# Cross attention on one core: two batches share one DRAM line, one SBUF slot, one load and one store

## The chip, the cores and the metric

One core of a Trainium2 chip runs the whole program. The metric is the device time of the program in microseconds, the median of several executions. A separate execution was taken by the hardware profiler; all rows below are from it.

## The reference, cut to what matters

```python
# x: (64, 512, 512) float32, ctx: (64, 77, 512) float32
scores  = einsum('brd,bfd->brf', x, ctx)        # 512 x 77 for each of 64 batches
weights = softmax(scores, axis=-1)
context = einsum('brf,bfd->brd', weights, ctx)
return x + context
```

## The kernel before

The host turns every batch of x so that the model dimension lies on the 128 partitions: a batch is 4 tiles of 128 rows (t) by 4 chunks of 128 model columns (c), 2048 float32 values on each partition. Behind them stand the 77 context rows, turned the same way (4 x 77 = 308 values), and padding up to W = 2368 values. So the input in DRAM is 64 batches of 128 lines of 9472 bytes, and the output 64 batches of 128 lines of 8192 bytes.

SBUF holds a ring of ten slots (`xc_sb`), one batch each. Batch b uses slot b % 10. SyncE (its DMA queue is SPq) issues the loads in order: the first ten at once, batch 0 in five pieces so that its work can start early, and then batch b + 10 as soon as `stored[slot]` says that the store of batch b has landed (`reload`, line 155). The sum x + context is written over x in the slot by VectorE (line 383, one instruction for each chunk c), and the store reads it from there. ScalarE issues the stores (line 343), except for the last two batches, whose four chunks SyncE stores one by one (`store_by_chunk`, line 167, lines of 512 bytes).

The engines run a software pipeline over the batches; in step t TensorE does four things, in this order: it turns the context of batch t - 1 (line 272), multiplies the scores of batch t (line 262, 64 matmuls), turns the probabilities of batch t - 1 (line 282), and multiplies the context of batch t - 2 (line 295). ScalarE takes the exponentials of batch t (line 353), copies the turned tiles, and at the end of step t issues the store of batch t - 2. GpSimd arranges the context columns of batch t + 1 (lines 204 and 205) behind a wait for that batch's load. A float32r copy of each operand and its remainder are multiplied together, which is what the "high" and "low" tiles are for; the change doesn't touch them.

The loops of ten steps are unrolled inside a hardware loop; `Batch` holds index, slot, and the round in which a slot is used, from which the counts of the waits follow. A wait for a DMA is a wait for the full count of 16 that it adds to its semaphore. The page counts 2208 packets under 512 B beside 138 DMA issues, 16 for each, and 8928 packets on the queue of ScalarE's 62 stores, 128 + 16 for each: a packet for each line, and a small one for each of the core's 16 DMA engines, which tells that this engine's 8 of the 128 lines are done. So a transfer has landed when the last of the 16 engines is through its 8 lines.

Of the kernel before, what the change touches and what calls it, by code (L numbers as in the profile page):

```python
# [35 lines left out]
F32 = mybir.dt.float32  # L36
# [11 lines left out]
KEYS = 77  # L48
LINE = 64


class Batch:


    def __init__(self, i, offset):
# [5 lines left out]
        self.offset = offset  # L61


def cross_attention(nc, xcT, outT):
    B, _, T, C, _ = outT.shape
    K, W = KEYS, xcT.shape[2]
    R = T * P
    Z = K - Q
# [8 lines left out]
    with ExitStack() as stack:  # L77
# [10 lines left out]
        xc_sb = [sbuf(f"xc_sb{s}", [P, W]) for s in range(UNROLL)]  # L88
        x_sb = [slot[:, 0:T * R].rearrange("p (t c r) -> p t c r", t=T, c=C) for slot in xc_sb]
        ctxT_sb = [slot[:, T * R:T * R + C * K].rearrange("p (c k) -> p c k", c=C) for slot in xc_sb]  # L90
# [18 lines left out]
        x_loaded = [semaphore(f"x_loaded{s}") for s in range(UNROLL)]  # L109
        first_ctx_loaded = semaphore("first_ctx_loaded")  # L110
        first_loaded = [None] + [semaphore(f"first_loaded{t}") for t in range(1, T)]
        stored = [semaphore(f"stored{s}") for s in range(UNROLL)]
# [22 lines left out]

        def tiles(bank):
            return bank[:, 0:T * K].rearrange("p (t k) -> p t k", t=T)
# [14 lines left out]
        def _(sp):  # L152
            def load(b):
                if b.offset > 0:
                    sp.dma_start(xc_sb[b.slot][:], xcT[b.index]).then_inc(x_loaded[b.slot], DMA)
                    return

                sp.dma_start(xc_sb[0][:, T * R:W], xcT[0, :, T * R:W]).then_inc(first_ctx_loaded, DMA)  # L158
                for t in range(T):
                    rows = slice(t * R, t * R + R)  # L160
                    sp.dma_start(xc_sb[0][:, rows], xcT[0, :, rows]).then_inc(first_loaded[t] if t else x_loaded[0], DMA)  # L161

            def store_by_chunk(b):

                for c in range(C):
                    sp.wait_ge(chunk_added, b.index * C + c + 1)
                    sp.dma_start(outT[b.index, :, :, c], x_sb[b.slot][:, :, c]).then_inc(stored[b.slot], DMA)

            def reload(i, t):
                b = Batch(i, t)  # L170

                sp.wait_ge(stored[b.slot], b.round * DMA)
                load(b)

            for t in range(UNROLL):
# [297 lines left out]
```

## Time and profile before

| | |
|---|---|
| median of 3 runs | 361.76 us (361.75 to 365.01) |
| profiled execution, its own time | 363.69 us |
| its span, first to last instruction | 361.8 us |
| granted TensorE clock, mean | 0.994 |
| busy: TensorE, weight loads, VectorE, ScalarE, GpSimd | 94, 81, 77, 74, 32% of the span |
| DMA | 144.90 MB, 400 GB/s over the span |
| HBM read and written | 77.59 MB, 67.11 MB |

The profiled execution took 1.9 us beyond its span and is 1.9 us above the median. Busy time says little here, since both TensorE and the DMA engines are busy almost all the time; what decides is which of them the other waits for, and when.

### The profile page before, as it was taken

The page shows a single profiled execution, that of the slowest core. Times are in us where ns is not written, and L with a number is a line of the kernel's source. Part 1 is how long each engine was busy: PE and PEld are TensorE (multiplying, and loading weights), DVE is VectorE, ACT ScalarE, POOL GpSimd, SP SyncE. Part 2 cuts the span into 40 slices and gives each one's busy share as a digit, 9 for nine tenths or more (in the row PEclk, how much of TensorE's full clock was granted, in tenths as well). Part 3 has the DMA queues.
Part 4 walks back from the last instruction along what each step waited for, and adds up shares of the span by engine and source line. Part 5 has one row for each costly group of instructions (what it writes and reads, how often), then busy time and mean ns, then how long its engine had stood idle before and what let it go on. Part 6 is the DMA issues. An engine that isn't in the chain of part 4 may idle for free.

```text
span 361.8 us, 13785 instructions
## 1 busy us (share of the span) xinstructions
PE 339.5 (94%) x5132; PEld 294.1 (81%) x5132; DVE 277.4 (77%) x519; ACT 267.7 (74%) x833; POOL 116.7 (32%) x262
## 2 busy tenths in 40 slices
PE   8799999999999999999999999999999989989971
PEld 6688888888888888888888888788788877878850
DVE  1388888888888788888788887877878768786782
ACT  1787778778877887788778777867768767686760
POOL 1432343234323432443244324234233242332410
PEclk9999999999999999999999999999999999999997
DMA  8999999999999999999999999999999999999467
GB/s 263 425 410 423 423 426 420 422 429 425 429 423 429 428 424 431 425 429 424 429 424 431 424 429 422 431 425 425 416 422 419 401 403 392 403 400 383 180 253 203
DMA packets 22958, 144.90 MB, mean 400 GB/s; under 512 B 2208, under 2 KB 6432, under 8 KB 6944
## 3 DMA queue, kind: packets, MB, share of 16 engines
q1 hardware_dynamic: 14016, 79.70, 54.3%
q10 hardware_dynamic: 8928, 65.02, 42.8%
q8 instruction: 9, 0.15, 0.1%
q14 instruction: 5, 0.04, 0.0%
HBM read 77.59 MB, written 67.11 MB: 400 GB/s over the span
## 4 chain that ended last, share of the span: by engine, by line
PE 57%; DMA 34%; ACT 4%; DVE 2%; issue 1%; SPq 1%; ACTq 0%; DVEq 0%
PE scores L262 26%; DMA outT<-xc_sb 20%; PE context L295 19%; DMA xc_sb<-xcT 14%; PE pT_ps L282 7%; PE ctx_ps L272 4%; ACT exps L353 2%; ACT pT L318 2%; DVE xc_sb L383 1%; DVE pT L388 1%; SPq L161 0%; ACT ctx L318 0%; DVEq L77 0%; ACTq L77 0%; SPq L158 0%
## 5 line engine op out<-in xcount | busy, mean ns | idle before, releaser
L318 ACT ACTIVATE pT<-pT_ps 96x512 fp32r<-96x512 f32 (+2 forms) x192 | 113.3, 590 | 72.7 <-PE pT_ps L282 70.4
L383 DVE TENSOR_TENSOR xc_sb<-context,xc_sb 128x512 f32<-128x512 f32 x256 | 164.5, 685 | 0.1
L262 PE MATMUL scores<-xc_sb 128*64 128x77 f32 x4096 | 152.3, 231 | 9.4 <-DMA xc_sb<-xcT 9.4
L262 PEld LDWEIGHTS scores<-xc_sb 128*64 128x64 f32 x4096 | 142.3, 136 | 22.0 <-DMA xc_sb<-xcT 15.1
L219 POOL TENSOR_TENSOR probs<-exps,inv_sum 128x308 f32<-128x308 f32 (+1 forms) x128 | 73.5, 596 | 228.7 <-DVE inv_sum L416 141.1
L295 PE MATMUL context<-pT,ctx 128*128 128x512 f32 x512 | 134.1, 404 | 0.8 <-issue 0.8
L295 PEld LDWEIGHTS context<-pT,ctx 128*128 128x128 f32 x512 | 91.4, 189 | 17.8 <-issue 1.2
L353 ACT ACTIVATE exps<-scores,neg_max 128x77 f32<-128x77 f32 x256 | 78.1, 317 | 7.5 <-DVE neg_max L408 7.5
L408 DVE TENSOR_REDUCE neg_max<-scores 128x4 f32<-128x308 f32 x64 | 30.6, 478 | 67.0 <-PE scores L262 67.0
L318 ACT ACTIVATE ctx<-ctx_ps 128x512 fp32r<-128x512 f32 (+1 forms) x128 | 75.6, 591 | 2.3
L353 ACT ACTIVATION_READ_ACCUMULATOR exps<-scores,neg_max 128x1 f32 x256 | 51.3, 201 | 0.0
L388 DVE TENSOR_TENSOR pT<-pT_ps,pT 77x512 fp32r<-77x512 f32 x64 | 43.3, 677 | 1.1 <-ACT pT L318 1.0
L388 DVE TENSOR_TENSOR ctx<-ctx_ps,ctx 77x512 fp32r<-77x512 f32 x64 | 43.3, 677 | 0.7 <-ACT ctx L318 0.6
L282 PE MATMUL pT_ps<-identity,probs 128*128 128x128 f32 x256 | 41.9, 286 | 2.0 <-DVE pT L388 2.0
L272 PEld LDWEIGHTS ctx_ps<-identity,ctx_cols 128*128 128x128 f32 x256 | 31.7, 140 | 9.4 <-issue 0.9
L272 PE MATMUL ctx_ps<-identity,ctx_cols 128*128 128x128 f32 x256 | 38.6, 273 | 0.7 <-DVE ctx L388 0.7
L282 PEld LDWEIGHTS pT_ps<-identity,probs 128*128 128x128 f32 x256 | 26.8, 140 | 7.7 <-POOL probs L219 1.9
L204 POOL COPY ctx_cols<-xc_sb 128x308 f32<-128x308 f32 x64 | 28.4, 444 | 1.7 <-DMA xc_sb<-xcT 1.7
L205 POOL COPY ctx_cols<-xc_sb 128x180 f32<-128x180 f32 x64 | 21.6, 338 | 0.0
L416 DVE RECIPROCAL inv_sum<-row_sum 128x4 f32<-128x4 f32 x64 | 11.4, 178 | 7.7 <-ACT exps L353 2.7
L244 PE MATMUL context<-ones 128*128 128x512 f32 x12 | 5.2, 614 | 1.5 <-DVE ones L374 1.5
L244 PEld LDWEIGHTS context<-ones 128*128 128x128 f32 x12 | 3.8, 327 | 2.4 <-DVE ones L374 1.5
(11 smaller groups left out, 3.9 us busy)
## 6 DMA issues: line engine op xcount, KB each, us to landing
xc_sb<-xcT SPq DMA_DIRECT2D x63, 1184.0 KB, 14.5
outT<-xc_sb ACTq DMA_DIRECT2D x62, 1024.0 KB, 18.9
outT<-xc_sb SPq DMA_DIRECT2D x8, 256.0 KB, 3.7
xc_sb<-xcT SPq DMA_DIRECT2D x4, 256.0 KB, 3.6
xc_sb<-xcT SPq DMA_DIRECT2D x1, 160.0 KB, 2.4
```

Source lines behind the costliest of these rows:

```text
L204: nc.gpsimd.tensor_copy(cols[:, :, 0:K], source[:])
L205: nc.gpsimd.tensor_copy(cols[:, :, K:K + Z], source[:, :, Q:K]).then_inc(ctx_cols_ready, 1)
L219: last = nc.gpsimd.tensor_tensor(probs[b.parity][:, :, cols], source, scale.to_broadcast(list(source.shape)), ALU.mult)
L262: last = nc.tensor.matmul(tiles(scores[b.parity])[h, t, :], x_sb[b.slot][:, t, c, h], ctxT_sb[b.slot][:, c, :], start=(c == 0), stop=(c == ...
L272: last = nc.tensor.transpose(ctx_ps[:, c * P:(c + 1) * P], ctx_cols[b.parity][:, c, :], identity[:])
L282: last = nc.tensor.transpose(pT_ps[:, t * P:(t + 1) * P], probs[b.parity][:, t, :], identity[:])
L295: last = nc.tensor.matmul(context[c][:], ctx[b.parity][n][:, c * P:(c + 1) * P], pT[b.parity][n][:], start=(n == 0), stop=(n == 1))
L318: return nc.scalar.activation(out, in_, ACT.Copy)
L353: last = nc.scalar.activation(exps[s][:, r, :], tiles(scores[s])[:, r, :], ACT.Exp, bias=neg_max[s][:, r:r + 1], accum_out=row_sum[s][:, r ...
L383: nc.vector.tensor_tensor(x, context[c][:].rearrange("p (t r) -> p t r", t=T), x, ALU.add).then_inc(chunk_added, 1)
L388: return nc.vector.tensor_tensor(out, value, high.bitcast(F32), ALU.subtract)
L408: nc.vector.tensor_reduce(neg_max[b.parity][:], tiles(scores[b.parity]), AX.X, ALU.max, negate=True).then_inc(neg_max_ready, 1)
```

## The change

The batches 2p and 2p + 1 become pair p. In DRAM a line of the input holds x of both batches and then both contexts: 18944 bytes, 32 pairs of 128 lines; a line of the output holds 16384 bytes. SBUF has five slots of two batches (`pair_sb`), the same bytes in total. There is one load and one store for a pair. The load is issued when the store of pair p - 5 has landed; the store is issued in every second step, at the end of step t for odd t, for the batches t - 3 and t - 2, where before each step issued that of batch t - 2. The waits of TensorE and GpSimd for a batch's data become waits for the pair's data. The first pair is loaded in seven pieces: context 0, the four tiles of batch 0, x of batch 1, context 1; the other four slots of the ring follow behind them on SPq. The last two batches are stored by chunk as before. No instruction of a compute engine is added, removed or moved.

```diff
--- before.py
+++ after.py
@@ -46,6 +46,8 @@
 DMA = 16
 WARM = 12
 KEYS = 77
+TILES = 4
+CHUNKS = 4
 LINE = 64
 
 
@@ -59,12 +61,14 @@
         self.parity = offset % 2
         self.round = i + offset // UNROLL
         self.offset = offset
+        self.pair = i * (UNROLL // 2) + offset // 2
 
 
 def cross_attention(nc, xcT, outT):
-    B, _, T, C, _ = outT.shape
-    K, W = KEYS, xcT.shape[2]
+    B, W = 2 * xcT.shape[0], xcT.shape[2] // 2
+    K, T, C = KEYS, TILES, CHUNKS
     R = T * P
+    N = T * R
     Z = K - Q
     assert 2 * Q < K < 3 * Q and K + Z <= P and R == C * P
     assert UNROLL % 2 == 0 and C * R * 4 <= 4 * 2048
@@ -85,9 +89,11 @@
             return stack.enter_context(nc.semaphore(name))
 
 
-        xc_sb = [sbuf(f"xc_sb{s}", [P, W]) for s in range(UNROLL)]
-        x_sb = [slot[:, 0:T * R].rearrange("p (t c r) -> p t c r", t=T, c=C) for slot in xc_sb]
-        ctxT_sb = [slot[:, T * R:T * R + C * K].rearrange("p (c k) -> p c k", c=C) for slot in xc_sb]
+        pair_sb = [sbuf(f"pair_sb{s}", [P, 2 * W]) for s in range(UNROLL // 2)]
+        x_sb = [pair_sb[s // 2][:, s % 2 * N:s % 2 * N + N].rearrange("p (t c r) -> p t c r", t=T, c=C)
+                for s in range(UNROLL)]
+        CTX = [slice(2 * N + n * C * K, 2 * N + n * C * K + C * K) for n in range(2)]
+        ctxT_sb = [pair_sb[s // 2][:, CTX[s % 2]].rearrange("p (c k) -> p c k", c=C) for s in range(UNROLL)]
         identity = sbuf("identity", [P, P])
         ones = sbuf("ones", [P, 512], F32R)
         neg_max = [sbuf(f"neg_max{s}", [P, T]) for s in range(2)]
@@ -106,10 +112,10 @@
         ctx_ps = psum("ctx_ps", [P, 512])
         context = [psum(f"context{c}", [P, R]) for c in range(C)]
 
-        x_loaded = [semaphore(f"x_loaded{s}") for s in range(UNROLL)]
+        pair_loaded = [semaphore(f"pair_loaded{s}") for s in range(UNROLL // 2)]
         first_ctx_loaded = semaphore("first_ctx_loaded")
-        first_loaded = [None] + [semaphore(f"first_loaded{t}") for t in range(1, T)]
-        stored = [semaphore(f"stored{s}") for s in range(UNROLL)]
+        first_loaded = [semaphore(f"first_loaded{t}") for t in range(T)]
+        pair_stored = [semaphore(f"pair_stored{s}") for s in range(UNROLL // 2)]
         identity_zeroed = semaphore("identity_zeroed")
         identity_ready = semaphore("identity_ready")
         pads_zeroed = semaphore("pads_zeroed")
@@ -133,6 +139,9 @@
         context_ready = semaphore("context_ready")
         chunk_added = semaphore("chunk_added")
 
+        def loaded(b):
+            return b.round * DMA + (DMA if b.slot > 1 else 2 * DMA)
+
         def tiles(bank):
             return bank[:, 0:T * K].rearrange("p (t k) -> p t k", t=T)
 
@@ -151,44 +160,43 @@
         @block.sync
         def _(sp):
             def load(b):
-                if b.offset > 0:
-                    sp.dma_start(xc_sb[b.slot][:], xcT[b.index]).then_inc(x_loaded[b.slot], DMA)
-                    return
-
-                sp.dma_start(xc_sb[0][:, T * R:W], xcT[0, :, T * R:W]).then_inc(first_ctx_loaded, DMA)
+                sp.dma_start(pair_sb[b.slot // 2][:], xcT[b.pair]).then_inc(pair_loaded[b.slot // 2], DMA)
+
+            def load_first():
+                sp.dma_start(pair_sb[0][:, CTX[0]], xcT[0, :, CTX[0]]).then_inc(first_ctx_loaded, DMA)
                 for t in range(T):
                     rows = slice(t * R, t * R + R)
-                    sp.dma_start(xc_sb[0][:, rows], xcT[0, :, rows]).then_inc(first_loaded[t] if t else x_loaded[0], DMA)
-
-            def store_by_chunk(b):
-
+                    sp.dma_start(pair_sb[0][:, rows], xcT[0, :, rows]).then_inc(first_loaded[t], DMA)
+                for part in (slice(N, 2 * N), CTX[1]):
+                    sp.dma_start(pair_sb[0][:, part], xcT[0, :, part]).then_inc(pair_loaded[0], DMA)
+
+            def reload(i, t):
+                b = Batch(i, t)
+
+                sp.wait_ge(pair_stored[b.slot // 2], b.round * DMA)
+                load(b)
+
+            load_first()
+            for t in range(2, UNROLL, 2):
+                load(Batch(0, t))
+
+            rounds = B // UNROLL - 1
+            with sp.Fori(0, rounds) as i:
+                for u in range(0, UNROLL, 2):
+                    reload(i, UNROLL + u)
+            for t in range(UNROLL + rounds * UNROLL, B, 2):
+                reload(0, t)
+
+            for t in range(B - 2, B):
+                b = Batch(0, t)
                 for c in range(C):
                     sp.wait_ge(chunk_added, b.index * C + c + 1)
-                    sp.dma_start(outT[b.index, :, :, c], x_sb[b.slot][:, :, c]).then_inc(stored[b.slot], DMA)
-
-            def reload(i, t):
-                b = Batch(i, t)
-
-                sp.wait_ge(stored[b.slot], b.round * DMA)
-                load(b)
-
-            for t in range(UNROLL):
-                load(Batch(0, t))
-
-            rounds = B // UNROLL - 1
-            with sp.Fori(0, rounds) as i:
-                for u in range(UNROLL):
-                    reload(i, UNROLL + u)
-            for t in range(UNROLL + rounds * UNROLL, B):
-                reload(0, t)
-
-            for t in range(B - 2, B):
-                store_by_chunk(Batch(0, t))
-
-            for s in range(UNROLL):
-                by_chunk = s in ((B - 2) % UNROLL, (B - 1) % UNROLL)
-                stores = len(range(s, B, UNROLL)) + (C - 1 if by_chunk else 0)
-                sp.wait_ge(stored[s], stores * DMA)
+                    sp.dma_start(outT[b.pair, :, t % 2, :, c], x_sb[b.slot][:, :, c]).then_inc(
+                        pair_stored[b.slot // 2], DMA)
+
+            for s in range(UNROLL // 2):
+                last = s == (B - 1) % UNROLL // 2
+                sp.wait_ge(pair_stored[s], (len(range(2 * s, B, UNROLL)) + (2 * C - 1 if last else 0)) * DMA)
 
         @block.gpsimd
         def _(pool):
@@ -223,7 +231,7 @@
             def step(i, t):
 
                 b = Batch(i, t + 1)
-                pool.wait_ge(x_loaded[b.slot], b.round * DMA + DMA)
+                pool.wait_ge(pair_loaded[b.slot // 2], loaded(b))
                 if t >= 1:
                     pool.wait_ge(ctx_turned, b.index - 1)
                 wait_for_sums(Batch(i, t))
@@ -250,12 +258,13 @@
             def score(b):
                 if b.offset == 0:
                     pe.wait_ge(first_ctx_loaded, DMA)
-                pe.wait_ge(x_loaded[b.slot], b.round * DMA + DMA)
+                if b.offset > 0:
+                    pe.wait_ge(pair_loaded[b.slot // 2], loaded(b))
                 if b.offset >= 2:
 
                     pe.wait_ge(exps_ready, b.index - 1)
                 for t in range(T):
-                    if b.offset == 0 and t > 0:
+                    if b.offset == 0:
                         pe.wait_ge(first_loaded[t], DMA)
                     for c in range(C):
                         for h in (slice(0, H), slice(H, P)):
@@ -340,7 +349,7 @@
             def store(b):
 
                 act.wait_ge(chunk_added, b.index * C + C)
-                act.dma_start(outT[b.index], x_sb[b.slot][:]).then_inc(stored[b.slot], DMA)
+                act.dma_start(outT[b.pair], pair_sb[b.slot // 2][:, 0:2 * N]).then_inc(pair_stored[b.slot // 2], DMA)
 
             def exponentiate(b):
 
@@ -361,7 +370,7 @@
                 if t >= 1:
                     complete_probs(Batch(i, t - 1))
                 high_ctx(Batch(i, t))
-                if t >= 2:
+                if t >= 3 and t % 2:
                     store(Batch(i, t - 2))
 
             steps(act, step, end=B)
@@ -457,16 +466,18 @@
 
     ctxT = np.asarray(ctx_1024).reshape(B, K, C, P).transpose(0, 3, 2, 1).reshape(B, P, C * K)
 
-    assert K == KEYS
+    assert K == KEYS and T == TILES and C == CHUNKS and B % 2 == 0
     W = -(-(R * C + C * K) // LINE) * LINE
-    xcT = np.zeros((B, P, W), np.float32)
-    xcT[:, :, 0:R * C] = xT
-    xcT[:, :, R * C:R * C + C * K] = ctxT
+    N = R * C
+    xcT = np.zeros((B // 2, P, 2 * W), np.float32)
+    xcT[:, :, 0:2 * N] = xT.reshape(B // 2, 2, P, N).transpose(0, 2, 1, 3).reshape(B // 2, P, 2 * N)
+    xcT[:, :, 2 * N:2 * N + 2 * C * K] = ctxT.reshape(B // 2, 2, P, C * K).transpose(0, 2, 1, 3).reshape(
+        B // 2, P, 2 * C * K)
 
     nc = bacc.Bacc("TRN2", target_bir_lowering=False, num_devices=1)
     xcT_dram = nc.dram_tensor("xcT", xcT.shape, F32, kind="ExternalInput").ap()
-    outT_dram = nc.dram_tensor("outT", (B, P, T, C, P), F32, kind="ExternalOutput").ap()
+    outT_dram = nc.dram_tensor("outT", (B // 2, P, 2, T, C, P), F32, kind="ExternalOutput").ap()
     cross_attention(nc, xcT_dram, outT_dram)
     result = run_bass_kernel_spmd(nc, [{"xcT": xcT}], core_ids=[0])
     outT = result.results[0]["outT"]
-    return np.ascontiguousarray(outT.transpose(0, 2, 4, 3, 1)).reshape(B, R, D)
+    return np.ascontiguousarray(outT.transpose(0, 2, 3, 5, 4, 1)).reshape(B, R, D)
```

## Rows read from the trace of the kernel before

**Rows 1.** Busy time of each engine over the span, instructions.

```profile
PE 339.5 (94%) x5132; PEld 294.1 (81%) x5132; DVE 277.4 (77%) x519; ACT 267.7 (74%) x833; POOL 116.7 (32%) x262
```

**Rows 2.** Chain that ended last, in order: start us, us, what.

```profile
202.12 2.31 PE scores L262 x64
...
207.31 2.31 PE scores L262 x64
...
213.63 22.73 DMA outT<-xc_sb
...
236.52 14.40 DMA xc_sb<-xcT
...
250.96 2.38 PE scores L262 x64
...
280.82 15.16 DMA xc_sb<-xcT
...
296.03 2.38 PE scores L262 x64
...
302.42 24.52 DMA outT<-xc_sb
...
326.96 14.54 DMA xc_sb<-xcT
...
341.54 2.38 PE scores L262 x64
```

**Rows 3.** Busy us by stretch: PE, PEld, DVE, ACT, POOL; clock, DMA share, GB/s.

```profile
60.00:80.00 20.00, 20.00 (x318) 17.47 (x317) 16.42 (x32) 16.29 (x52) 7.25 (x16) 1.00 1.01 425
...
300.00:320.00 20.00, 18.53 (x292) 15.98 (x292) 15.71 (x30) 15.59 (x49) 6.83 (x15) 1.00 1.01 394
```

**Rows 4.** DMA from 340 to 342 us: GB/s in 40 slices, then queues.

```profile
GB/s 164 0 0 0 0 0 189 0 0 0 0 0 0 164 0 0 0 0 0 0 164 0 0 0 0 0 164 0 0 0 0 0 164 0 0 0 0 0 0 164
...
q10 hardware_dynamic: 22, 0.05, 6.6%
q1 hardware_dynamic: 2, 0.01, 1.2%
```

**Rows 5.** DMA queues from 60 to 200 us: packets, MB, share.

```profile
q1 hardware_dynamic: 3738, 31.51, 53.3%
q10 hardware_dynamic: 3865, 28.14, 47.7%
```

**Rows 6.** DMA queues from 350 to 362 us, stores by chunk.

```profile
q1 hardware_dynamic: 4224, 2.10, 61.5%
```

**Rows 7.** DMA issues: sizes, median us from issue to landing.

```profile
xc_sb<-xcT SPq DMA_DIRECT2D x63, 1184.0 KB, 14.5
outT<-xc_sb ACTq DMA_DIRECT2D x62, 1024.0 KB, 18.9
```

**Rows 8.** Timeline of the first steps: start us, us, instructions, idle before.

```profile
10.54 2.38 PE L262 MATMUL scores<-xc_sb 128*64 128x77 f32 x64 [1.00 <-DMA xc_sb<-xcT]
...
14.75 2.38 PE L262 MATMUL scores<-xc_sb 128*64 128x77 f32 x64
...
20.29 2.38 PE L262 MATMUL scores<-xc_sb 128*64 128x77 f32 x64
...
21.32 0.39 ACTq L343 DMA_DIRECT2D outT<-xc_sb  x1
```

**Rows 9.** Timeline of the last steps, DMA issues.

```profile
347.77 0.35 ACTq L343 DMA_DIRECT2D outT<-xc_sb  x1
...
350.32 7.26 SPq L167 DMA_DIRECT2D outT<-xc_sb  x8
```

**Rows 10.** Who waited for whom: us in total, times, longest.

```profile
POOL probs L219 <- DMA xc_sb<-xcT: 87.7, 23, 4.2
...
PEld scores L262 <- DMA xc_sb<-xcT: 15.1, 24, 1.2
```

**Rows 11.** Instruction fetch queue over the whole span.

```profile
q8 instruction: 9, 0.15, 0.1%
```

More of the change, by code:

```diff
@@ L153, in load @@
             def load(b):
-                if b.offset > 0:
-                    sp.dma_start(xc_sb[b.slot][:], xcT[b.index]).then_inc(x_loaded[b.slot], DMA)
-                    return
-                sp.dma_start(xc_sb[0][:, T * R:W], xcT[0, :, T * R:W]).then_inc(first_ctx_loaded, DMA)
+                sp.dma_start(pair_sb[b.slot // 2][:], xcT[b.pair]).then_inc(pair_loaded[b.slot // 2], DMA)
+            def load_first():
+                sp.dma_start(pair_sb[0][:, CTX[0]], xcT[0, :, CTX[0]]).then_inc(first_ctx_loaded, DMA)
                 for t in range(T):
                     rows = slice(t * R, t * R + R)
-                    sp.dma_start(xc_sb[0][:, rows], xcT[0, :, rows]).then_inc(first_loaded[t] if t else x_loaded[0], DMA)
-            def store_by_chunk(b):
-                for c in range(C):
-                    sp.wait_ge(chunk_added, b.index * C + c + 1)
-                    sp.dma_start(outT[b.index, :, :, c], x_sb[b.slot][:, :, c]).then_inc(stored[b.slot], DMA)
+                    sp.dma_start(pair_sb[0][:, rows], xcT[0, :, rows]).then_inc(first_loaded[t], DMA)
+                for part in (slice(N, 2 * N), CTX[1]):
+                    sp.dma_start(pair_sb[0][:, part], xcT[0, :, part]).then_inc(pair_loaded[0], DMA)
             def reload(i, t):
                 b = Batch(i, t)
-                sp.wait_ge(stored[b.slot], b.round * DMA)
+                sp.wait_ge(pair_stored[b.slot // 2], b.round * DMA)
                 load(b)
-            for t in range(UNROLL):
+            load_first()
+            for t in range(2, UNROLL, 2):
                 load(Batch(0, t))
@@ L179, in _ @@
             with sp.Fori(0, rounds) as i:
-                for u in range(UNROLL):
+                for u in range(0, UNROLL, 2):
                     reload(i, UNROLL + u)
-            for t in range(UNROLL + rounds * UNROLL, B):
+            for t in range(UNROLL + rounds * UNROLL, B, 2):
                 reload(0, t)
             for t in range(B - 2, B):
-                store_by_chunk(Batch(0, t))
-            for s in range(UNROLL):
-                by_chunk = s in ((B - 2) % UNROLL, (B - 1) % UNROLL)
-                stores = len(range(s, B, UNROLL)) + (C - 1 if by_chunk else 0)
-                sp.wait_ge(stored[s], stores * DMA)
+                b = Batch(0, t)
+                for c in range(C):
+                    sp.wait_ge(chunk_added, b.index * C + c + 1)
+                    sp.dma_start(outT[b.pair, :, t % 2, :, c], x_sb[b.slot][:, :, c]).then_inc(
[3 more added lines that the diff above has]
+                sp.wait_ge(pair_stored[s], (len(range(2 * s, B, UNROLL)) + (2 * C - 1 if last else 0)) * DMA)
         @block.gpsimd
```

## The prediction

> **What bounds the kernel now.** I read the busy times first: TensorE is busy 339.5 of 361.8 us [rows 1], and the DMA engines' share is 1.01 in the stretch shown of the middle [rows 3]. Both could be the bound, so the chain of waits decides. Up to 207 us it is TensorE alone: one batch's scores start 5.19 us after the last's (202.12, 207.31) [rows 2]. Batch 3 started at 20.29 [rows 8], and (207.31 - 20.29) / 5.19 = 36, so this is batch 39 and nothing had held TensorE between them. Behind it the chain turns into a ring: a store lands, its slot is loaded, the scores start, two steps later the next store is issued. One turn advances 8 batches (scores of b + 2, store of b, load and scores of b + 10). The scores of the turns start at 250.96, 296.03 and 341.54 (batches 47, 55, 63): 5.63 and 5.69 us per batch [rows 2]. So TensorE sets the pace for the first 36 batches and the transfers for the last 24; the waits for loads are short, 24 of them [rows 10].
>
> Is it bandwidth? A batch moves 1184 KB in and 1024 KB out [rows 7], 2.26 MB, at 425 GB/s [rows 3] 5.32 us. The ring turns at 5.66. The difference shows near the end. From 340 to 342 us, while the last load (issued at 326.96, landed at 341.50) [rows 2] is still on its way, both queues together take 7.8% of the 16 engines, little over the 6.3% that is one engine, and the strip shows single packets with gaps of six or seven slots of 50 ns, about the 0.31 us of a line [rows 4]. Fifteen engines are through and **one engine is late**. That engine has done the lines of 64 loads and, by where the ring stands, about 56 stores by 341.5, which is 60 batches in some 337 us, 5.61 us each, 0.29 more than the mean engine. Every transfer waits for it, and it never idles. This late engine is the bound, with a debt that grows from the first load on. The Trainium skill (DMA: Bandwidth & Descriptors, Latency and other measured facts) says that two of the engines are usually slower in traces. The trace agrees in kind, with one at 5.61 against 5.32.
>
> **What the change does to the price of a line.** From 60 to 200 us, 28.14 MB in lines of 8192 bytes are 3435 packets, and 47.7% of 16 engines times 140 us is 1068 us: 311 ns each. Loads: 31.51 MB are 3327 packets of 9472 bytes in 1194 us, 359 ns [rows 5]. The stores by chunk are lines of 512 bytes: 61.5% of 16 x 12 us is 118.1 us for 4224 packets, 28 ns [rows 6]. From 28 to 311 ns over 7680 bytes is 36.9 ns per 1000 bytes, which leaves **9 ns for a packet as such**. A line of twice the length should take 9 ns less than two. By the skill (same page, Why small descriptors are slow) a packet has about 3 cycles of fixed cost. At the 850 MHz that the page gives the fabric this is an estimated 3.5 ns, and the saving below would be 1.7 us and the result 2.6 us later.
>
> Term 1, fewer packets. On the late engine 64 loads and 56 stores are 120 x 8 = 960 lines by the time of the last load; 480 packets fall away, at 9 ns: **-4.5 us** with a little for half of the completion packets. Bounds: 0, if the cost isn't there for long lines, and what rival A gives.
>
> Term 2, the start. Batch 1 arrives at 10.5 and batch 2's scores begin at 14.75 [rows 8]. Now batch 2 comes with batch 3: 10.5 + 2 x 1.21 MB / 425 GB/s = 16.2, so TensorE slips by 1.5 us. The first store moves from 21.32 [rows 8] by this slip and by a step of 5.19 to about 28. The loads of the full ring, 10 x 2.85 us behind the start at some 4 us, keep the engines busy until 33, the store of 2.1 MB (4.9 us) runs beside and behind them until 38, and the second one follows at 38.4. All this lies beside the late engine's queue, which is longer. A gap of 0 to 2 us; I take **+0.5**.
>
> Term 3, the last load. It brings batches 62 and 63 together. Before, batch 62's scores ran while the last load was still landing. Now both batches start behind it, and the second comes one TensorE step later: **+5.2** [rows 2]. Bounds: 5.2 if the load is what TensorE waits for, 0 if TensorE is behind anyway.
>
> Term 4, the end. The store of batch 61 was issued at 347.77, 6.2 us after the last scores began, and the eight stores by chunk from 350.32 [rows 9]. Now 60 and 61 go together at that moment: 8 x 311 ns = 2.5 us more on every engine, in front of and between the chunk stores. These had some slack (8 x 32 x 28 ns = 7.2 us of lines in the 11.5 us to the end). 0 to 2.5; I take **+1.5**.
>
> The rest has one answer. Waits: GpSimd waits for the load of t + 1 in front of the probabilities of batch t, and its wait of up to 4.2 us [rows 10] is nothing TensorE waited for as long as GpSimd had time left; for odd t it now waits for a pair and for even t not at all. When the load is late, TensorE's turning of probabilities is held with it, as now. ScalarE issues 31 DMAs instead of 62, the issue is a third of a microsecond on its queue and off the chain. The ring's lookahead: the store of the earlier batch of a pair waits one step longer, so a turn has 7 batches instead of 8. A turn must hold 6.2 us from scores to the store, a store of 2.1 MB and a load of 2.4 MB packet by packet beside the other queue (2 x 10.6) and some 3 us of starting and landing, 30 us, and has 7 x 5.5 = 38. The late engine doesn't run dry.
>
> Sum: -4.5 + 0.5 + 5.2 + 1.5 = +2.7. The profiled execution's 363.7 would become 366.4, its span 364.5. The runs shown have their median 1.9 below the profiled one, so 361.8 + 2.7 = **364.5 us**.
>
> **Rival A, faster: the late engine's lag is a price per packet.** What delays it isn't seen in the rows. If each line costs it 0.29 us / 16 = 18 ns extra whatever its length, doubled lines halve that. It gains another 0.145 x 60 = 8.7 us: the last load lands at 341.5 - 4.5 - 8.7 + 0.5 = 328.8, and TensorE, 1.5 us late from the start, needs batch 62 at 20.29 + 1.5 + 59 x 5.19 = 328. The last scores begin at 334.0, then 20.3 us to the end as now (361.8 - 341.54), and 1.5: 355.8, or **356** against the median. For it: the late engine is late in loads and stores both. Against: no row shows an event at the start or end of a line that only one engine pays, and an engine that shares its way with other traffic would lose by time, that is by bytes. I take the second as likelier, not as shown.
>
> **Rival B, slower: long lines save nothing, and each pair is paid for in waiting.** It decides when a line of 18944 bytes takes 2 x 359 ns or more on the late engine, whether as one packet or cut into two (then the change doesn't do what it says). Packets of 16 KB exist: instruction fetch, 9 of 0.15 MB in all, so one uncut packet is likely [rows 11]. Those 9 took 0.1% of 16 engines, 0.6 us or more for each, which is no bargain per byte. Then term 1 is 0, the start's gap 1, the end 2: +8.2, **370 us**.
>
> **How the numbers follow.** Forecast 0.48, from 362.5 to 367; A 0.30, from 354 to 359; B 0.22, from 367 to 371. About 1% (3.6 us) is what a measurement of this kernel can tell from no change, and the line between same and slower, 365.4, runs through the forecast's own range: about 0.34 of it below, 0.14 above. Faster: A but for its top end, 0.29. Same: 0.35. Slower: B and the rest of the forecast, 0.36. The range for 8 in 10 leaves out the ends of A and B: 355.5 to 369.
>
> **What would show it.** Packets: about 11500 where there were 22958, fewer if nothing is cut. Mean price of a load line 709 ns and of a store line 613 from 60 to 200 us. Batch 2's scores at about 16, a first store near 28. TensorE alone in the chain until about batch 40, then turns of 8 to 10 batches. The last load lands near 338, batch 62's and 63's scores 5.2 us apart behind it, with no DMA wait for 63. If the last load lands near 329 it is A; near 342 or later, B. If all of it holds but the end is long, the terms of the last 20 us were mis-sized. I would be altogether wrong if the engines swap places: another one late, or none.

## The result and the profile after

The changed kernel takes 369.94 us (median of 4 runs, 369.3 to 371.34) where the kernel before takes 362.15: 1.021 times, 95% interval 1.0166 to 1.0253. Forecast were 364.5 us and a range up to 369.0. The profiled executions differ less than the medians do: 369.42 us with a span of 367.5 against 363.69 with a span of 361.8. So 5.7 us of the 7.8 can be followed in the two traces; the other 2 are that the execution of before that was profiled was 1.5 us slower than its median, and that of after 0.5 us quicker.

The page after, the lines that answer to [rows 1, 7] and the strips of 40 slices:

```profile
PE 339.9 (92%) x5132; PEld 295.0 (80%) x5132; DVE 277.3 (75%) x519; ACT 268.2 (73%) x833; POOL 116.9 (32%) x262
...
DMA  7997799999999999999999999999999999999748
GB/s 255 430 433 321 276 404 416 378 420 427 424 421 435 430 425 431 423 433 409 419 420 416 408 402 401 410 419 424 418 401 418 417 403 426 415 404 396 302 201 257
DMA packets 14174, 144.88 MB, mean 394 GB/s; under 512 B 1232, under 2 KB 5584, under 8 KB 6096
...
pair_sb<-xcT SPq DMA_DIRECT2D x31, 2368.0 KB, 14.9
outT<-pair_sb ACTq DMA_DIRECT2D x31, 2048.0 KB, 16.9
```

TensorE's busy time has not moved. The packets fell from 22958 to 14174, so the long lines went through uncut; the forecast's 11500 halved all of them, where the pieces of the first pair and the stores by chunk stay as they were. In the strip two slices stand out, 321 and 276 GB/s, where before the slices from 9 us on were at 410 or more for most of the run (425 in the stretch of [rows 3]). The same by stretches, with columns as in [rows 3], first the kernel before:

```profile
20.00:60.00 40.00, 40.00 (x635) 35.08 (x634) 32.92 (x62) 31.79 (x96) 14.49 (x32) 1.00 1.01 419
```

and the changed kernel:

```profile
20.00:40.00 20.00, 19.12 (x281) 16.82 (x278) 14.64 (x28) 13.71 (x45) 5.45 (x12) 0.96 0.85 362
40.00:60.00 20.00, 20.00 (x318) 17.56 (x317) 16.52 (x32) 15.97 (x49) 7.27 (x16) 1.00 0.93 358
...
300.00:320.00 20.00, 19.10 (x276) 16.37 (x270) 16.07 (x31) 15.13 (x50) 5.78 (x14) 1.00 1.01 412
```

The DMA share is 0.85 and 0.93 there; before it was 1.01 over these 40 us. One minus the share, over 20 us each, is 3.0 + 1.4 = 4.4 us in which the mean engine had nothing to do. The rates agree: some 360 GB/s for 419. The first steps show how it came (answers to [rows 8]):

```profile
17.73 4.00 PE L271 MATMUL scores<-pair_sb 128*64 128x77 f32 x64 [2.77 <-DMA pair_sb<-xcT]
...
24.52 2.38 PE L271 MATMUL scores<-pair_sb 128*64 128x77 f32 x64
```

and, from 30 us on,

```profile
31.24 2.88 ACTq L352 DMA_DIRECT2D outT<-pair_sb  x1
...
40.68 15.44 SPq L163 DMA_DIRECT2D pair_sb<-xcT  x2
...
42.20 0.34 ACTq L352 DMA_DIRECT2D outT<-pair_sb  x1
```

Batches 2 and 3 came together at 17.7, 3.0 us after batch 2's start before, not 1.5. Behind the wait the scores of batch 2 took 4.00 us for 2.38; the granted clock is 0.95 in the first 20 us and 0.96 in the next, and was 1.00. Batch 3 started at 24.52, 4.2 us late. The first store went out at 31.24 and its issue alone held ScalarE's queue for 2.88 us (0.39 before). Its landing let out the first reload at 40.68, and the second store followed at 42.20. With the loads of the five slots done and one store alone to carry, the engines ran dry before these two came: the slice of 276 GB/s is the one from 36.8 to 46 us.

The chain, answer to [rows 2]:

```profile
129.11 2.31 PE scores L271 x64
135.53 16.47 DMA outT<-pair_sb
...
254.60 2.38 PE scores L271 x64
...
283.29 14.91 DMA pair_sb<-xcT
...
298.24 2.38 PE scores L271 x64
...
309.84 16.96 DMA outT<-pair_sb
326.82 15.06 DMA pair_sb<-xcT
...
341.92 2.38 PE scores L271 x64
```

A turn of the ring takes 43.7 us for 8 batches, 5.46 us a batch where it was 5.63 to 5.69. But the chain turns from TensorE to the ring behind the scores at 129.11, which are batch 23's, and before behind those at 207.31, batch 39's; the forecast had "about batch 40". The last load landed at 341.88, 0.4 us later than before (341.50), and not near 338. [rows 4] showed one engine at work on the last load, 1.5 us ahead of its landing: one line and one small packet on queue q1. The same window now, 1.9 us ahead of the landing:

```profile
q10 hardware_dynamic: 29, 0.48, 55.5%
q1 hardware_dynamic: 10, 0.02, 2.5%
```

Ten packets in 0.02 MB are one line and nine small ones, so nine of the 16 engines reported the end of this load after 340 us, where it was one. The 16 semaphore updates that the trace keeps of each transfer say the same. Before, the store that landed at 326.94 had its fifteenth update 16.9 us earlier, and the last load 6.2 us. In the changed kernel the store that landed at 326.80 had it 3.3 us earlier, and the last load 0.9 us. No single engine is far behind the others any more. Seven were through before 340 us, the first of them 7.2 us ahead of the last engine.

Two batches came with this load:

```profile
341.92 2.38 PE L271 MATMUL scores<-pair_sb 128*64 128x77 f32 x64 [0.52 <-DMA pair_sb<-xcT]
...
347.09 2.38 PE L271 MATMUL scores<-pair_sb 128*64 128x77 f32 x64
...
355.88 8.38 SPq L194 DMA_DIRECT2D outT<-pair_sb  x8
```

Batch 63's scores begin 5.17 us behind batch 62's. From there to the end of the span it is 20.4 us, and was 20.3. So the difference of the spans is 0.4 + 5.2 + 0.1 = 5.7 us. Line prices from 60 to 200 us, answer to [rows 5]:

```profile
q1 hardware_dynamic: 1882, 31.71, 54.8%
q10 hardware_dynamic: 1859, 27.15, 45.5%
```

31.71 MB are 1674 lines of 18944 bytes in 54.8% of 2240 us (16 engines times 140 us): 733 ns, where twice the price of before is 718 and the forecast 709. Stores: 615 ns, where twice the price is 622 and the forecast 613. Together the two long lines cost 1348 ns for 1340, so by the mean these rows show no saving. The trace's records of single packets divide it. The median load line takes 705 ns, 7 less than two of the 356 of before, and the median store line 611, 7 less than two of 309. But 11% of the load lines take over 3% longer than the median, 949 ns on average, and before it were 4%, at 395.

### The profile page after: what moved, and what is told of

Read it like the earlier page. It is cut to its first block, busy times and chain, and to the rows that moved or that the text cites. A ratio compares the mean times of both kernels' runs of the same rounds, so it can differ in the third digit from the quotient of the medians.

```text
span 367.5 us, 13593 instructions
## 1 busy us (share of the span) xinstructions
PE 339.9 (92%) x5132; PEld 295.0 (80%) x5132; DVE 277.3 (75%) x519; ACT 268.2 (73%) x833; POOL 116.9 (32%) x262
## 2 busy tenths in 40 slices
DMA packets 14174, 144.88 MB, mean 394 GB/s; under 512 B 1232, under 2 KB 5584, under 8 KB 6096
## 4 chain that ended last, share of the span: by engine, by line
DMA 47%; PE 39%; ACT 6%; issue 2%; DVE 2%; ACTq 1%; SPq 1%; DVEq 0%
DMA pair_sb<-xcT 24%; DMA outT<-pair_sb 23%; PE scores L271 19%; PE context L304 12%; PE pT_ps L291 5%; PE ctx_ps L281 3%; ACT exps L362 3%; ACT pT L327 2%; DVE pair_sb L392 1%; ACTq L352 1%; ACT ctx L327 1%; DVE pT L397 1%; SPq L169 0%; SPq L171 0%; DVEq L81 0%
## 5 line engine op out<-in xcount | busy, mean ns | idle before, releaser
L271 PE MATMUL scores<-pair_sb 128*64 128x77 f32 x4096 | 154.2, 233 | 13.9 <-DMA pair_sb<-xcT 13.7
L271 PEld LDWEIGHTS scores<-pair_sb 128*64 128x64 f32 x4096 | 143.9, 137 | 26.7 <-DMA pair_sb<-xcT 19.3
L392 DVE TENSOR_TENSOR pair_sb<-context,pair_sb 128x512 f32<-128x512 f32 x256 | 164.6, 685 | 0.1
L212 POOL COPY ctx_cols<-pair_sb 128x308 f32<-128x308 f32 x64 | 28.6, 448 | 1.6 <-DMA pair_sb<-xcT 1.6
L213 POOL COPY ctx_cols<-pair_sb 128x180 f32<-128x180 f32 x64 | 21.8, 341 | 0.0
L252 PE MATMUL context<-ones 128*128 128x512 f32 x12 | 4.4, 533 | 1.5 <-DVE ones L383 1.5
## 6 DMA issues: line engine op xcount, KB each, us to landing
outT<-pair_sb ACTq DMA_DIRECT2D x31, 2048.0 KB, 16.9
```

Source lines behind the costliest of these rows:

```text
L212: nc.gpsimd.tensor_copy(cols[:, :, 0:K], source[:])
L213: nc.gpsimd.tensor_copy(cols[:, :, K:K + Z], source[:, :, Q:K]).then_inc(ctx_cols_ready, 1)
L271: last = nc.tensor.matmul(tiles(scores[b.parity])[h, t, :], x_sb[b.slot][:, t, c, h], ctxT_sb[b.slot][:, c, :], start=(c == 0), stop=(c == ...
L392: nc.vector.tensor_tensor(x, context[c][:].rearrange("p (t r) -> p t r", t=T), x, ALU.add).then_inc(chunk_added, 1)
```

## The experiments

All ratios are to the kernel before, measured beside the run; the runs were on different chips, so two of them are compared by their ratios first. The changed kernel itself has 1.0210 (1.0166 to 1.0253). Where a kernel splits lines in halves, the line in DRAM is laid out as context 0, x 0, x 1, context 1 (same length), so that a half is one piece. Diffs are cut to the lines that matter.

### The last load, the length of the lines, the depth of the ring

**e1_last_in_halves.** The load of pair 31, the last, as two, with a semaphore of its own for batch 63; GpSimd's first twelve steps are written out ahead of its loop:

```diff
+            sp.dma_start(pair_sb[b.slot // 2][:, 0:W], xcT[b.pair, :, 0:W]).then_inc(pair_loaded[b.slot // 2], DMA)
+            sp.dma_start(pair_sb[b.slot // 2][:, W:2 * W], xcT[b.pair, :, W:2 * W]).then_inc(last_loaded, DMA)
```

> The changed kernel with the line laid out as context 0, x 0, x 1, context 1, so that either half is one piece, and with the load of the last pair issued as two loads of half the line. Theory S (the pairs lose 5 us in the first 60 us, while five slots of two leave the transfer engines without work, and 5.2 us at the end, as batches 62 and 63 both wait for one load): the first half lands some 3 to 5 us ahead of the second, batch 62's scores run beside the second half, and the last scores start right behind the last landing; 4 to 5 us less than the changed kernel, 365 us. Theory L (long lines are what costs, on one late engine): the end isn't the matter, 368 us or more.

Measured: 369.24 us, 1.0200 (1.0183 to 1.0217). Nothing came back, as theory L had it. Its timeline says why:

```profile
331.20 2.38 PE L280 MATMUL scores<-pair_sb 128*64 128x77 f32 x64 [0.45 <-DMA pair_sb<-xcT]
...
336.39 2.38 PE L280 MATMUL scores<-pair_sb 128*64 128x77 f32 x64
...
341.58 2.38 PE L280 MATMUL scores<-pair_sb 128*64 128x77 f32 x64
...
346.77 2.38 PE L280 MATMUL scores<-pair_sb 128*64 128x77 f32 x64
```

Batch 60 waits for its pair until 331.20, and from there TensorE needs three steps to batch 63 whatever the last load does. At TensorE's pace of 5.19 us it would have had to start near 326.0 for batch 63 to start at 341.54, as before. So the 5.2 us aren't lost at the last load alone: batch 60 is late by as much already.

**e2_cut_lines.** Pairs as they are, but each half a block of its own in DRAM and in the access pattern, so 256 lines of 9472 (8192) bytes in a transfer:

```diff
+                halves = pair_sb[b.slot // 2][:].rearrange("p (h w) -> p h w", h=2)
+                sp.dma_start(halves, xcT[b.pair].rearrange("h p w -> p h w")).then_inc(pair_loaded[b.slot // 2], DMA)
```

> The changed kernel with pairs in slots, loads, stores and waits as they are, but the lines cut to 9472 and 8192 bytes (256 lines a transfer; in DRAM each half of a pair is a block of its own). Theory S: the long lines are a gain of about 0.08 us a batch, so cutting them costs 4 to 5 us: 374 us, with a turn of the ring at 5.53 to 5.55 us a batch in place of 5.46. Theory L: at most 370 us, and nearer to 365.

371.41 us, 1.0249 (1.0232 to 1.0266), 22110 packets. Between the two theories. It is 1.5 us slower than with long lines, which the two intervals don't separate, and here the first store's issue held ScalarE for 5.1 us, so even that isn't the lines alone. The turn of its ring is 5.48 us a batch for 5.46. e14 tries the same without the hold.

**e3_seven_pairs and e4_before_14.** `UNROLL = 14` in the changed kernel and in the kernel before.

> The changed kernel with seven slots of two batches (the step loop unrolled 14 times) in place of five. Theory S: the first seven loads last until some 46 us, past the first store, so the transfer engines have no gap; 5 us less from that, and the last load no longer waits for as many stores, so that TensorE sets the pace: 358 to 364 us. Theory L: the late engine has as many long lines as before, 368 to 370 us.

> The kernel before with fourteen slots in place of ten. It had no gap at the start, and its end is set by all that the late engine has to move (64 loads and 64 stores at some 5.55 us plus the stores by chunk, 360 us). Theory S: 360 to 362 us, so that depth is worth much to pairs and little to single batches. If depth alone gives this kernel as much as it gives the pairs, the gap at the start isn't what the pairs lost.

387.36 us (1.0687, 1.0669 to 1.0704) and 381.07 us (1.0499, 1.0460 to 1.0538): both theories missed. The loop of fourteen steps had a price of its own. In e3:

```profile
q8 instruction: 47, 0.77, 0.7%
...
114.25 2.09 PE L304 MATMUL context<-pT,ctx 128*128 128x512 f32 x8
121.10 1.11 PE L281 MATMUL ctx_ps<-identity,ctx_cols 128*128 128x128 f32 x4 [4.76 <-issue]
122.14 3.08 PE L271 MATMUL scores<-pair_sb 128*64 128x77 f32 x42
127.04 1.80 PE L271 MATMUL scores<-pair_sb 128*64 128x77 f32 x22 [1.82 <-issue]
```

47 instruction fetches where there were 9, and TensorE stands for 4.76 and 1.82 us behind "issue", three times in the run, with its matmuls at half pace after it (the four transposes of 0.60 us take 1.11, the scores' 42 matmuls 3.08; the granted clock from 120 to 140 us is 0.68). The depth of the ring can't be read from these two. What e3 does show: with seven slots of two, and the first store not held, the DMA share from 20 to 60 us is 1.01; the gap needs the small ring.

### Loads and stores apart

**e6_single_loads, e7_single_stores, e8_six_pairs, e9_before_waits.**

```diff
e6  +  for n in range(2): half = slice(n * W, n * W + W)
    +      sp.dma_start(pair_sb[b.slot // 2][:, half], xcT[b.pair, :, half]).then_inc(x_loaded[b.slot + n], DMA)
e7  +  if t >= 2:   act.dma_start(outT[b.pair, :, b.parity], x_sb[b.slot][:]).then_inc(stored[b.slot], DMA)
e8  -UNROLL = 10   +UNROLL = 12
e9  +  if b.offset == 2: pe.wait_ge(x_loaded[4], DMA)      (in the kernel before)
```

> The changed kernel (line: context 0, x 0, x 1, context 1) with every load issued as two loads of half the line, 9472 bytes, with a semaphore for each batch; stores and slots stay paired. Theory S (start and granularity): batch 2 arrives alone, TensorE is on time at the start (scores of batch 3 near 20.3), and at the end the batches arrive one by one; the first store still goes out a step late. The load's share of the loss comes back, 5 us or more: 362 to 365 us. Theory R (what counts is that a reload waits for the store of two batches, 7 batches in a turn of the ring in place of 8): the late store stays, so 368 to 370 us.

> The changed kernel with every store issued for one batch, at the end of each step, lines of 8192 bytes; loads and slots stay paired. Theory S: the loads of the first pairs still come late, TensorE still starts batch 3 four us later than before, and the last batches arrive in twos: 367 to 370 us, with the transfer engines a little busier from 20 to 60 us. Theory R: the first half of a pair's store is out of the way a step earlier, the load of the pair follows sooner: 363 to 366 us.

> The changed kernel with six slots of two batches (step loop unrolled 12 times). With fourteen the loop no longer fitted: 47 packets of instruction fetch in place of 9, and TensorE stood still for some 10 us three times. If the loop of twelve steps fits (9 or 10 fetch packets): theory S and R both say that the sixth pair covers the gap of the first 60 us and that the turn of the ring holds 9 batches, so 360 to 364 us. If it doesn't fit (40 packets or more): 380 us or more, and depth can't be tried in this way.

> The kernel before with one wait more: the scores of batch 2 wait for the load of batch 4 too, so TensorE stands still for some 6 us at the start, and everything of it comes 6 us later, as in the changed kernel (4 us). Theory S: the transfer engines have nothing to do for part of this time, after the first ten loads, and as the late engine sets the pace to the end most of it comes back in the total: 365 to 368 us. Rival: the ring's slack of the first 200 us takes it up, 362 to 363 us, and the start of the changed kernel isn't its loss either.

e6: 372.64 us, 1.0280 (1.0225 to 1.0335). No better than the pairs, against both theories. TensorE was on time at the start, and then this:

```profile
27.04 5.09 ACTq L349 DMA_DIRECT2D outT<-pair_sb  x1
...
30.71 2.38 PE L268 MATMUL scores<-pair_sb 128*64 128x77 f32 x64
32.18 0.59 ACT L324 ACTIVATE pT<-pT_ps 96x512 fp32r<-96x512 f32 x1 [4.62 <-issue]
...
39.00 2.38 PE L268 MATMUL scores<-pair_sb 128*64 128x77 f32 x64
```

The issue of the first store takes 5.09 us, ScalarE's next copy waits 4.62 us for "issue", and the scores of batches 5 and 6 are 8.3 us apart instead of 5.2. So TensorE lost 3.1 us here instead. Its ring turned at 5.58 us a batch (289.74 to 334.38). Why it is slower there than the changed kernel's 5.46 isn't settled.

e7: 367.57 us, 1.0139 (1.0087 to 1.0190), within theory S's range of 367 to 370. That is 2.4 us less than the changed kernel, though the two intervals touch. The DMA share from 20 to 60 us is 0.98.

e8: 385.44 us, 1.0653 (1.0585 to 1.0720), 46 instruction fetches: twelve steps don't fit either.

e9: 364.17 us, 1.0035 (1.0003 to 1.0068). TensorE is 6.4 us late at batch 3 (26.65), more than in the changed kernel, and it costs 1.8 us by the medians, 1.3 by the ratio, between the two expectations. The DMA share from 20 to 60 us is 0.99. The ring turns only from 303 us on; the slack of the steps before took most of the delay up. So TensorE's late start as such is not what is paid for; that the idle time of the transfer engines is what counts, fits with it.

### The start by batch, ScalarE's steps written out, no pairs but the wait

**e10_start_halves, e11_act_peel, e12_single_both.**

```diff
e11 -  steps(act, step, end=B)
    +  steps(act, step, end=B, peel=PEEL + UNROLL, rounds=ROUNDS - 1)
e10 as e11, and
    +  sp.dma_start(pair_sb[1][:, 0:W], xcT[1, :, 0:W]).then_inc(batch2_loaded, DMA)
    +  if 2 <= t < UNROLL + 2:   act.dma_start(outT[b.pair, :, b.parity], x_sb[b.slot][:]).then_inc(stored[b.slot // 2], DMA)
e12 loads as in e6 and stores as in e7, and in reload
    +  for n in range(2): sp.wait_ge(stored[b.slot + n], b.round * DMA)
```

> The changed kernel (line: context 0, x 0, x 1, context 1) with its first round alone done by batch: batch 2 has a load of its own, and the first ten batches are stored one by one, each a step after its last work as in the kernel before; from the second round on all is in pairs. For this ScalarE's first thirteen steps are written out ahead of its loop. Theory G (each microsecond in which the transfer engines stand idle in the first 60 us, 7 of them by the strip of rates, comes back at the end, since one late engine is busy from then on to the last load): idle time near 1 us and 362 to 364 us. Theory R (the turn of the ring with 7 batches of lookahead in place of 8 costs all the way): 368 us or more.

> The changed kernel with nothing but ScalarE's first thirteen steps written out ahead of its loop. The first store's issue held ScalarE's queue for 2.9 us in the changed kernel and up to 5.3 us in others where it was the first one and in the loop, and 0.4 us where the first one stood ahead of the loop. If this place in the loop is the cause: 0.4 us here, 1 to 2 us less idle time of the transfer engines, 368 to 369 us. If the size of the store or the loads then queued are the cause: 2.9 us as before and 370 us.

> Loads and stores all by batch, lines of 9472 and 8192 bytes, as in the kernel before; of the pairs only this is left, that SyncE waits for the stores of both batches of a slot of two before it loads either again (and the place in DRAM). Theory G: the first reload goes out one step later than before, 2 to 3 us of idle time of the transfer engines, 363 to 365 us. Theory R: the lookahead of 7 batches is what costs, 367 us or more, with an idle share all through.

e11: 367.14 us, 1.0153 (1.0100 to 1.0205). The hold is gone, so that goes with the place in the loop and not with the size of the store or the loads then queued. The median is 2.8 us lower, 2.1 by the ratios; the share from 20 to 60 us is 0.95. That is 1 us better than either reading had it.

```profile
28.28 0.39 ACTq L352 DMA_DIRECT2D outT<-pair_sb  x1
...
38.64 0.34 ACTq L352 DMA_DIRECT2D outT<-pair_sb  x1
```

The gain can't be put down to the hold alone. The first store also went out 3.0 us sooner than in the changed kernel (28.28 for 31.24), ahead of any hold, since in this execution TensorE kept its full granted clock behind the wait: batch 2's scores took 2.38 us and batch 3 began at 22.02, not 24.52. The four runs of e11 spread from 366.31 to 369.94, the two with the higher mean clock below the two with the lower, and its interval overlaps that of the changed kernel.

e10: 365.76 us, 1.0085 (1.0062 to 1.0108), clear of the changed kernel, and 1.8 us above the range of theory G. There is no idle time left from 20 to 60 us, first store at 21.56:

```profile
20.00:60.00 40.00, 40.00 (x635) 35.11 (x634) 32.84 (x63) 31.75 (x98) 14.48 (x32) 1.00 1.00 415
...
120.00:340.00 220.00, 209.84 (x3234) 182.41 (x3230) 173.08 (x322) 167.53 (x523) 73.36 (x163) 1.00 0.99 408
```

```profile
327.80 2.38 PE L283 MATMUL scores<-pair_sb 128*64 128x77 f32 x64 [0.51 <-DMA pair_sb<-xcT]
...
338.75 2.38 PE L283 MATMUL scores<-pair_sb 128*64 128x77 f32 x64 [0.51 <-DMA pair_sb<-xcT]
...
343.92 2.38 PE L283 MATMUL scores<-pair_sb 128*64 128x77 f32 x64
```

Its last load lands at 338.70, and the forecast had "near 338"; batch 63 starts 5.17 us behind it, and the span is 364.3. From 120 us on all is in pairs as in the changed kernel: 4.2 us of the 7.8 (4.5 by the ratios) were lost in the first round. How they divide between the load of batch 2, the late and large first stores, the hold and the clock isn't separated, since e10 takes all of them away.

e12: 361.69 us, 0.9979 (0.9962 to 0.9996). A reload that waits for two stores, with 7 batches of lookahead in place of 8, costs nothing when the transfers are by batch. Theory R falls, and theory G's 363 to 365 missed too: the idle time that it expected didn't come (share 1.01 from 20 to 60 us).

### Both ends, and the lines again

**e13_both_ends** (e10, and the last five pairs loaded in halves with `odd_loaded` for the odd batch; TensorE's and GpSimd's last steps behind their loops) and **e14_cut_lines_peel** (e2 with the edit of e11).

> The kernel with its first round by batch (e10) and now the last five pairs also loaded as two halves each, with a semaphore for the odd batch; TensorE's and GpSimd's last eleven steps are written out behind their loops. Theory (what is left of the loss is the end, where batches arrive in twos and the second has to wait a step of 5.2 us): the last scores begin right behind the last landing, 4 to 5 us less than e10, 361 us, a little faster than the kernel before since the middle of the ring turns at 5.46 a batch. Rival (the middle in pairs costs): 364 us or more.

> Pairs in slots, loads and stores, lines cut to 9472 and 8192 bytes as in e2, and ScalarE's first thirteen steps written out as in e11, so that against e11 (367.1 us) only the length of the lines differs. If 9 ns for each packet saved is right on the late engine: 4 us more, 371 us, and 72 ns a batch on the turn of the ring. If what counts is the number of transfers and not of lines: 1 us more at most, 368 us, and 20 to 30 ns a batch, as in e2.

e13: 364.92 us, 1.0061 (1.0041 to 1.0082), no more than 0.8 us under e10 and 3 to 4 short of the theory's 361; the rival's 364 or more is what came.

```profile
309.28 18.77 DMA pair_sb<-xcT
...
328.10 2.38 PE L295 MATMUL scores<-pair_sb 128*64 128x77 f32 x64 [1.80 <-DMA pair_sb<-xcT]
...
333.27 2.38 PE L295 MATMUL scores<-pair_sb 128*64 128x77 f32 x64
...
338.46 2.38 PE L295 MATMUL scores<-pair_sb 128*64 128x77 f32 x64
```

Batch 60 had its own load, and its scores still started no sooner (328.10) than in e10, where it comes with the whole pair (327.80); from there it is again three TensorE steps to batch 63. The load of this half took 18.8 us to land, where the last whole pair of e10 took 16.5 (322.23 to 338.70). By the semaphore updates half of the engines were through it at 316.3 and the last at 328.05. Why it was so slow isn't shown. So the end of the loss stands as seen, in steps of 5.2 us behind a pair that comes late, but loading by batch at the end alone doesn't give it back, and what would is open. A middle in pairs that costs, the rival, can't be told from it.

e14: 369.92 us, 1.0192 (1.0155 to 1.0228), against 1.0153 of e11. That is 0.4% by the ratios, 1.4 us, or 2.8 us by the medians, with intervals that overlap. The turn of the ring is at 5.49 us a batch for 5.46, 30 ns, as the second reading had it. Over the 38 batches from 24 to 62 these are 1.1 us; the rest needn't be the lines, since in the profiled execution of e14 the clock fell behind the wait (batch 3 at 23.49, in e11 at 22.02) and the share from 20 to 60 us is 0.92, in e11 0.95. Its prices from 60 to 200 us:

```profile
q1 hardware_dynamic: 3565, 31.80, 54.9%
q10 hardware_dynamic: 3518, 27.16, 46.0%
```

Two cut lines of a load cost 733 ns, as much as the long one of the changed kernel, and two of a store 622 for 615. The slow load lines are here as well (6% over the median of 356 by more than 3%, 504 ns on average), so they don't come from the length.

## Why the prediction was wrong

The forecast was +2.7 us in spans and +5.7 came; the other 2.5 us between 364.5 and 369.94 are medians against profiled executions (2.1) and a median of before that came out at 362.15 and not 361.76. The last load should have landed at 341.5 - 4.5 + 0.5 = 337.5 and landed at 341.88. These 4.4 us are terms 2 (2.7 more than forecast) and 1 (1.7 less gain), taken from the last load of e10, which has no idle time at the start and landed at 338.70. Term 4 gave 1.4 back.

**Term 2, the start: this step failed.** It was put at +0.5 with 2 as its upper bound. The engines idled 4.4 us, and doing the start by batch (e10) brings the last load forward by 3.2 us and the median by 4.2. Four things went wrong in it. The pair arrived at 17.7 and not at 16.2, since I took the bandwidth of the middle for the first 20 us. TensorE ran its next matmuls at a lower granted clock behind the wait, at least in this execution. The first store held its issuing engine for 2.9 us, which no row of before shows. And I covered the gap with the late engine's longer queue, which wasn't there yet: the last load of the first round landed at 34.60, and fifteen engines were through it at 33.84, 0.8 us earlier.

How far the idle time explains the total, over the kernels with pairs in some form whose step loop fits (40 us times 1 minus the share from 20 to 60 us, then the median): e10 0 us and 365.8, e13 0 and 364.9, e7 0.8 and 367.6, e11 2.0 and 367.1, e14 3.2 and 369.9, e6 3.2 and 372.6, the changed kernel 4.4 and 369.9, e1 4.8 and 369.2, e2 4.8 and 371.4. They rise together, and e6 lies off by some 3 us, for a reason that isn't known.

**What bounds the kernel: right for before, not for after.** That transfers set the pace of the second half held in both, and so did one late engine before: the semaphore updates of its stores show the last one 1.6 us or less behind the fifteenth until 100 us and 16.9 us behind at 327. But the forecast let this engine go on as the bound, and named "another one late, or none" as what would make it altogether wrong. In the changed kernel the last engine is 3.3 us behind the fifteenth at 327 and 0.9 at the last load, and the ring binds from batch 23 and not 40. What holds the ring at 5.46 us a batch instead is open: at the last load nine engines end within 1.9 us and seven are ahead of them. So the pace agrees with the forecast's 5.5 without its reason. Cut lines don't bring the late engine back (e14: 2.6 us at most behind the fifteenth for what lands from 320 to 343 us), transfers by batch do (e12: up to 12.9 us), and why isn't shown.

**Term 1, fewer packets: too large.** The difference of prices between short and long packets gave 9 ns each, 4.5 us in all. Cutting the lines costs 30 ns a batch (e14 against e11) instead of 72, 1.1 us over the ring's batches, and the mean prices show 0 ns for a load line and 7 for a store line. The price as such carried over from lines of 512 bytes, with 7 ns for 9 by the medians; what took the gain away are the slow load lines, which the forecast didn't have. In e10 the last load lands 2.8 us ahead of before; the part of it that isn't the lines has no explanation here. The Trainium skill's about 3 cycles for a packet (DMA: Bandwidth & Descriptors, Why small descriptors are slow), 1.7 us by the estimate made ahead of the runs, is nearer to the 1.1 us of the kernel than my 4.5, while the estimate's 3.5 ns a packet is half of what the packets show.

**Term 3, the last load: the size right, 5.17 us.** The reason was too narrow. e1 and e13 show that it isn't the last load's doing: batch 60 is late already, and splitting the last loads doesn't change that.

**Term 4, the end: 1.5 forecast, 0.1 measured.** Its lower bound, 0, was nearer, for which the forecast had named the slack of the chunk stores.

**The lookahead** of 7 batches was costed at nothing, and e12 shows it at nothing for transfers by batch.

**Rival B** gave the measured time, 370 us, and its sign, a last load near 342, came too. Its reason, that long lines save nothing, fits the mean prices better than my 4.5 us. But it wanted 8.2 us in spans where 5.7 came, with 1 us for the start and 2 for the end; the time itself was luck. **Rival A**, 356 us, wanted the lag to be a price per line. The lag did shrink, but it did so with cut lines as well, and the lines alone moved the pace by 30 ns a batch (e14 against e11) where A wants 145.

Left over are some 3.4 us between e10 and the kernel before. 2.4 of them are in the spans, -2.8 for the last load and +5.2 behind it. No version here beats the kernel before by more than e12's 0.2%, and that one has no long lines and no large transfers.

## What to carry to other kernels

Where transfers set the pace, look first at when the engines that move the data are first idle: most of that time came back at the end here (4.4 us idle, 3.2 us of span), while what a compute engine loses early may be absorbed (e9 lost 6.4 us and paid 1.3 to 1.8). Coarser transfers moved the first store from 21.3 to 31.2 us. Doing the first round in small pieces took that loss away (e10), though it left the kernel 0.85% slower than before. Before one says that the slowest of several engines is the bound, look whether it still is after the change. And unrolling further isn't free: with 12 or 14 steps in the loop instead of 10 this kernel had 46 or 47 instruction fetches for 9 and took 381 to 387 us.

## What the runs showed of the hardware

- The issue of the first store held ScalarE's queue for 2.4 to 5.3 us in e1, e2, e6, e8 and the changed kernel, where ScalarE's first DMA of the run stood inside its hardware loop, and for 0.39 us in all the kernels where it stood ahead of the loop (before, e3, e4, e7, e9 to e13; 0.43 in e14). What the engine waits for inside isn't shown.
- Unrolled 14 times, TensorE stood for 4.8 and 1.8 us behind "issue" in one pass, three times in the run (e3), and the granted clock was 0.68 as the mean of the 20 us around it, with matmuls at twice their time. The 46 or 47 fetch packets of 16 KB on the page go with it; the runs with 9 to 15 show no such stall.
- After an idle TensorE of 2.8 us the next 64 matmuls took 4.00 us for 2.38. It isn't so each time: behind a wait for batch 2 they took 3.65 to 4.37 us in the changed kernel, e1, e3, e7, e9 and e14, and 2.38 in e2, e8 and e11.
- One of the 16 DMA engines fell ever further behind the others in the kernel before: 1.6 us or less behind the fifteenth until 100 us, 16.9 us at 327. With the same bytes in transfers of twice the size the last one was 3.3 us behind at 327.
- A packet costs some 7 ns as such between lines of 9472 and 18944 bytes (356 and 705 ns, medians of all load lines) and of 8192 and 16384 (309 and 611).
